# A second attention core with 32-column value tiles, a transposed output and denominators spread by a matmul

### What is the reference?

```python
q = (Q @ Wq.T + bq).reshape(b, l, NHEAD, D_HEAD)
k = (K @ Wk.T + bk).reshape(b, l, NHEAD, D_HEAD)
v = (V @ Wv.T + bv).reshape(b, l, NHEAD, D_HEAD)
scores = jnp.einsum('bqhd,bkhd->bhqk', q, k) / sqrt(D_HEAD)
attn = jax.nn.softmax(scores, axis=-1)
out = jnp.einsum('bhqk,bkhd->bqhd', attn, v).reshape(b, l, D_MODEL)
return out @ Wo.T + bo
# used as: x = x + tanh(g_xattn[1]) * xattn(layernorm(x), ctx, ctx)
```

### What was edited?

The second layer's core is a new function, `attention_core_cols`. Values are padded to 32 columns a head (16 values, a column of ones, 15 zeros) and are the stationary operand; the 128 columns of the transposed probabilities move. Four heads fill the 128 partitions of one slot, four slots one PSUM bank: the result stands transposed. ScalarE copies that bank to SBUF once a sequence, one matmul with a constant 0/1 matrix spreads each head's denominator over its 32 partitions, VectorE takes the reciprocal of the whole bank and multiplies. The stage that transposed the result is gone, and the output product runs over four slots of padded weights. Scores, maxima, shift, exponential, transposition and copy are as before, but KBD has two buffers instead of three, and the output one bank instead of two.

```diff
+    c[:, C_SUM:C_SUM + P] = t[:, None] == 32 * (t[None, :] // 32) + DH
...
+        def attention_core_cols(tag, QT, KT, V, AOT):
+                ER, PR, KR = 4, 2, 2
+                OS = sb_in(c, f"{tag}_OS", [P, 2, BANK])
+                RD = sb_in(c, f"{tag}_RD", [P, BANK])
...
+                O = PS[:, 6, :]
+                SUMS = PS[:, 7, :]
...
+                        def values(h):
+                            b, chunk = h // 2, h % 2
+                            pe.wait_ge(s_pt, h + 1)
+                            if chunk == 0 and b >= 1:
+                                pe.wait_ge(s_os, b)
+                            for n in range(8):
+                                rows, slot = slice(32 * (n % 4), 32 * (n % 4) + 32), 2 * chunk + n // 4
+                                ins = nc.tensor.matmul(O[rows, slot * P:(slot + 1) * P], V[:, b, 8 * chunk + n, :],
+                                                       PT[:, h % PR, n * P:(n + 1) * P], start=True, stop=True,
+                                                       skip_group_check=True)
+                            ins.then_inc(s_pv, 1)
+                        def sums(b):
+                            pe.wait_ge(s_os, b + 1)
+                            if b >= 1:
+                                pe.wait_ge(s_rd, b)
+                            nc.tensor.matmul(SUMS, CONST[:, C_SUM:C_SUM + P], OS[:, b % 2, :], start=True,
+                                             stop=True).then_inc(s_sum, 1)
+                        for h in range(STEPS + 4):
+                            if h < STEPS:
+                                scores(h)
+                            if 2 <= h < STEPS + 2:
+                                turn(h - 2)
+                            if 3 <= h < STEPS + 3:
+                                values(h - 3)
+                            if h % 2 == 1 and h >= 5:
+                                sums((h - 5) // 2)
...
+                        def recip(b):
+                            dve.wait_ge(s_sum, b + 1)
+                            if b >= 1:
+                                dve.wait_ge(s_ao, b)
+                            nc.vector.reciprocal(RD[:, :], SUMS).then_inc(s_rd, 1)
+                        def norm(b):
+                            dve.wait_ge(s_rd, b + 1)
+                            nc.vector.tensor_tensor(
+                                AOT[:, :, b * S:(b + 1) * S], OS[:, b % 2, :].rearrange("p (i s) -> p i s", s=S),
+                                RD[:, :].rearrange("p (i s) -> p i s", s=S), ALU.mult).then_inc(s_ao, 1)
+                        for h in range(STEPS + 7):
+                            if h < STEPS:
+                                largest(h)
+                            if h % 2 == 0 and h >= 6 and (h - 6) // 2 < B:
+                                recip((h - 6) // 2)
+                            if h < STEPS:
+                                shift(h)
+                            if h % 2 == 0 and h >= 6 and (h - 6) // 2 < B:
+                                norm((h - 6) // 2)
...
+                        def columns(b):
+                            act.wait_ge(s_pv, 2 * b + 2)
+                            if b >= 2:
+                                act.wait_ge(s_ao, b - 1)
+                            nc.scalar.copy(OS[:, b % 2, :], O).then_inc(s_os, 1)
+                        for h in range(STEPS + 4):
+                            if 2 <= h < STEPS + 2:
+                                copy(h - 2)
+                            if h % 2 == 1 and h >= 5 and (h - 5) // 2 < B:
+                                columns((h - 5) // 2)
+                            if h < STEPS:
+                                act.wait_ge(s_shift, h + 1)
+                                nc.scalar.activation(E[:, h % ER, :], E[:, h % ER, :], ACT.Exp,
+                                                     scale=DH ** -0.5).then_inc(s_exp, 1)
...
-            for name, shape in (("V", [P, B, NH, DH + 1]), ("KT", [P, KD, T]),
+            for name, shape in (("V", [P, B, NH, 32]), ("KT", [P, KD, T]),
...
-                    attention_core("l1a", QT, l1["KT"], l1["V"], AO, NH, causal=False)
-                transpose_all("l1a_ao", AO, ZT)
-                add_product("l1a_o", [(ZT, k) for k in range(KD)], WO, l1["BR"][:, 1, :], 1)
+                    attention_core_cols("l1a", QT, l1["KT"], l1["V"], AOT)
+                add_product("l1a_o", [(AOT, k) for k in range(4)], WO, l1["BR"][:, 1, :], 1)
```

More of the change, by code:

```diff
@@ L40 @@
 ROUTED = (2 * T + 8 * (SLOTS - 1)) // SLOTS
-C_IDENT, C_DECAY, C_COS, C_SIN, C_CAUSAL, C_LESS, C_HEAD, C_IOTA, C_END = (
-    0, 128, 256, 384, 512, 640, 768, 776, 792)
+C_IDENT, C_DECAY, C_COS, C_SIN, C_CAUSAL, C_LESS, C_HEAD, C_IOTA, C_SUM, C_END = (
+    0, 128, 256, 384, 512, 640, 768, 776, 792, 920)
 def shape_constants():
@@ L340, in _, with project @@
                         nc.scalar.copy(pair_target(dst, i), pair_bank(i, src.dtype)).then_inc(s_odd, 1)
-        def project(tag, W, sources, jobs_of, ones=None, loads=(), combine=None):
+        def project(tag, W, sources, jobs_of, ones=None, zeros=None, loads=(), combine=None):
             BLOCKS = T // BANK
@@ L408, in _ @@
                     if ones is not None:
-                        dve.wait_ge(s_one, 1)
+                        dve.wait_ge(s_one, 1 if zeros is None else 2)
                     for n in range(BLOCKS):
@@ L418, in _ @@
                         nc.gpsimd.memset(ones, 1.0).then_inc(s_one, 1)
+                    if zeros is not None:
+                        nc.gpsimd.memset(zeros, 0.0).then_inc(s_one, 1)
                     if combine is not None:
@@ L639, in _, with scores, turn, largest @@
                                                      scale=DH ** -0.5).then_inc(s_exp, 1)
+        def attention_core_cols(tag, QT, KT, V, AOT):
+            with ExitStack() as c:
+                ER, PR, KR = 4, 2, 2
+                KBD = sb_in(c, f"{tag}_KBD", [P, KR, 4, P])
+                E = sb_in(c, f"{tag}_E", [P, ER, 2 * BANK])
+                PT = sb_in(c, f"{tag}_PT", [P, PR, 2 * BANK])
+                NM = sb_in(c, f"{tag}_NM", [P, ER, 8])
+                OS = sb_in(c, f"{tag}_OS", [P, 2, BANK])
+                RD = sb_in(c, f"{tag}_RD", [P, BANK])
+                names_ = ("kbd", "s", "max", "shifted", "exp", "turned", "pt", "pv", "os", "sums", "rd", "ao")
+                (s_kbd, s_s, s_max, s_shift, s_exp, s_turn, s_pt, s_pv, s_os, s_sum, s_rd, s_ao) = (
+                    sem(f"{tag}_{n}") for n in names_)
+                bank = lambda h, half: PS[:, 2 * (h % 2) + half, :]
+                both = lambda h: PS[:, 2 * (h % 2):2 * (h % 2) + 2, :].rearrange("p u (g s) -> p (u g) s", s=P)
+                TP = PS[:, 4:6, :].rearrange("p u n -> p (u n)")
+                O = PS[:, 6, :]
+                SUMS = PS[:, 7, :]
+                STEPS = 2 * B
+                with nc.Block() as block:
+                    @block.gpsimd
+                    def _(pool):
+                        for h in range(STEPS):
+                            b, chunk = h // 2, h % 2
+                            if h >= KR:
+                                pool.wait_ge(s_s, h - KR + 1)
+                            nc.gpsimd.tensor_tensor(
+                                KBD[:, h % KR, :, :],
+                                KT[:, chunk, b * S:(b + 1) * S].rearrange("p (o s) -> p o s", o=1)
+                                .broadcast_to([P, 4, S]),
+                                CONST[:, C_HEAD:C_HEAD + 4].rearrange("p (h o) -> p h o", o=1)
+                                .broadcast_to([P, 4, S]),
+                                ALU.mult).then_inc(s_kbd, 1)
+                    @block.tensor
+                    def _(pe):
+                        def scores(h):
+                            b, chunk = h // 2, h % 2
+                            pe.wait_ge(s_kbd, h + 1)
+                            if h >= 2:
+                                pe.wait_ge(s_shift, h - 1)
+                            for half in range(2):
+                                rows = slice(64 * half, 64 * half + 64)
+                                ins = nc.tensor.matmul(bank(h, half), QT[rows, chunk, b * S:(b + 1) * S],
+                                                       KBD[rows, h % KR, :, :], start=True, stop=True)
+                            ins.then_inc(s_s, 1)
+                        def turn(h):
+                            pe.wait_ge(s_exp, h + 1)
+                            if h >= 1:
+                                pe.wait_ge(s_pt, h)
+                            for n in range(8):
+                                ins = nc.tensor.transpose(TP[:, n * P:(n + 1) * P],
+                                                          E[:, h % ER, n * P:(n + 1) * P], IDENT)
+                            ins.then_inc(s_turn, 1)
+                        def values(h):
+                            b, chunk = h // 2, h % 2
+                            pe.wait_ge(s_pt, h + 1)
```

(51 more changed lines are left out.)

### What does the profiler show before the change?

One profiled execution on the slowest core, in us unless ns is written; L12 is line 12 of the kernel. 1 busy time (PEld: TensorE's weight loads), 2 busy tenths in 40 slices (PEclk: granted clock), 3 DMA queues, 4 the chain that ended last, 5 costly groups with the idle time before them and its releaser, 6 DMA issues. The chain is left out here.

```text
span 1876.2 us, 31097 instructions
## 1 busy us (share of the span) xinstructions
PE 1451.0 (77%) x10025; PEld 1278.2 (68%) x10042; DVE 1119.4 (60%) x2506; ACT 878.5 (47%) x1869; POOL 681.0 (36%) x645
## 2 busy tenths in 40 slices
PE   1799981499999999758996379999666926354797
PEld 0457771499999999536786379999665812243586
DVE  6356633377777777446656247777452458776665
ACT  4244440477777777225542137777315326352321
POOL 2222104344545444523212604444531920205243
PEclk8899985699999999879987689999888968675899
DMA  8000004345655654210001416777210010001001
GB/s 287 1 1 1 1 10 186 106 185 217 235 188 227 228 187 187 83 53 1 1 1 34 151 35 213 235 226 229 77 45 27 1 50 1 19 10 53 0 1 46
DMA packets 75486, 179.95 MB, mean 96 GB/s; under 512 B 11697, under 2 KB 58033, under 8 KB 66177
## 3 DMA queue, kind: packets, MB, share of 16 engines
q1 hardware_dynamic: 56736, 149.91, 22.9%
q0 software_dynamic: 6144, 16.79, 2.8%
q10 hardware_dynamic: 12512, 12.06, 1.8%
HBM read 150.16 MB, written 28.57 MB: 95 GB/s over the span
## 5 line engine op out<-in xcount | busy, mean ns | idle before, releaser
L1386 POOL TENSOR_TENSOR l0m_e_DL<-l0m_e_DN,l0m_e_DH 128x256 fp32r<-128x256 f32 x184 | 200.0, 1088 | 219.4 <-ACT l0m_e_DH L1257 219.4
L1204 PE MATMUL PS<-l0m_e_CH,l0m_e_UH 128*128 128x256 f32 x736 | 211.3, 287 | 1.5 <-DVE l0m_e_CL L1345 1.5
L1204 PE MATMUL PS<-l0m_e_CH,l0m_e_UL 128*128 128x256 f32 x736 | 209.5, 285 | 0.0
L1204 PE MATMUL PS<-l0m_e_CL,l0m_e_UH 128*128 128x256 f32 x736 | 209.4, 285 | 0.0
L1317 DVE TENSOR_TENSOR l0m_e_UL<-l0m_e_U,l0m_e_UH 128x512 fp32r<-128x512 f32 x184 | 126.9, 690 | 45.8 <-ACT l0m_e_UH L1248 45.8
L1329 DVE SCALAR_TENSOR_TENSOR l0m_e_HR<-PS,l0m_e_BU,l0m_e_SG 128x256 f32<-128x256 f32 x184 | 89.1, 484 | 105.9 <-ACT l0m_e_SG L1265 104.7
L1386 POOL TENSOR_TENSOR l1m_e_DL<-l1m_e_DN,l1m_e_DH 128x256 fp32r<-128x256 f32 x92 | 94.3, 1026 | 153.5 <-ACT l1m_e_DH L1257 153.4
L1204 PEld LDWEIGHTS PS<-l0m_e_CH,l0m_e_UH 128*128 128x128 f32 x736 | 142.6, 194 | 1.9 <-ACT l0m_e_UH L1248 1.9
L1204 PEld LDWEIGHTS PS<-l0m_e_CL,l0m_e_UH 128*128 128x128 f32 x736 | 142.5, 194 | 0.0
L1204 PEld LDWEIGHTS PS<-l0m_e_CH,l0m_e_UL 128*128 128x128 f32 x736 | 142.4, 193 | 0.0
L1248 ACT CAST l0m_e_UH<-l0m_e_U 128x512 fp32r<-128x512 f32 x184 | 112.5, 612 | 57.3 <-PEq L1486 57.2
(11 more groups left out here) (455 smaller groups left out, 4528.3 us busy)
## 6 DMA issues: line engine op xcount, KB each, us to landing
l0m_e_U<-in_l_up SPq DMA_DIRECT2D x23, 2048.0 KB, 8.2
l0m_e_DN<-in_l_down SPq DMA_DIRECT2D x23, 1024.0 KB, 5.0
l1m_e_U<-in_l_up SPq DMA_DIRECT2D x23, 1024.0 KB, 7.0
l1m_e_DN<-in_l_down SPq DMA_DIRECT2D x23, 512.0 KB
rows_by_expert<-ZERO SPq DMA_DIRECT2D x1, 5888.0 KB, 27.0
l0m_e_ROW<-rows_by_expert SPq DMA_DIRECT2D x23, 256.0 KB, 5.0
results_by_expert<-l0m_e_Y ACTq DMA_DIRECT2D x23, 256.0 KB, 2.1
l1m_e_ROW<-rows_by_expert SPq DMA_DIRECT2D x23, 256.0 KB, 3.8
```

Of the source, the lines that this page charges most:

```text
L1204: ins = nc.tensor.matmul(hb(f)[:, a * SLOTS:(a + 1) * SLOTS], w[:, f % RING, k, a, :], x[:, j, k, :], start=(p == 0), stop=(p == len(passe ...
L1386: nc.gpsimd.tensor_tensor(DL[:, f % RING, :], DN[:, j, f, :], DH[:, f % RING, :].bitcast(F32), ALU.subtract).then_inc(s_dl, 1)
```

### How long did it take before?

| what | value |
|---|---|
| time, median of 3 (lowest to highest) | 1879.29 us (1878.68 to 1880.36) |
| profiled execution: its own time, its span | 1878.01 us, 1876.2 us |
| busy share of the span | PE 77%, PEld 68%, DVE 60%, ACT 47%, POOL 36% |
| second attention core | from about 850.0 us to 976.7 us |
| transposition of its result | to 983.7 us |
| output product, with the residual | to 999.0 us |
| 860 to 960 us (100 us) | PE busy 100.00, PEld 78.86, DVE 69.11, ACT 55.16, POOL 26.05; granted clock 1.00 |
| 1600 to 1640 us (40 us), another layer | PE busy 16.16; granted clock 0.67 |
| 1560 to 1600 us (40 us), another layer | PE busy 28.66; granted clock 0.97 |

### What did the forecast say?

The prediction took a once-a-sequence ring of waits through TensorE, VectorE and ScalarE to bound the new core: 202 us against 126.7 (+75), transposition stage -7.0, output product +14, together +82 us, so 1960 us, 8 times in 10 between 1938 and 1985.

### What happened to the run time?

Run time went up by 4.4%.

The changed kernel takes 1962.36 us (median of 9 runs) against 1879.49 us (median of 10): 1.0438 times as long, 95% interval 1.0426 to 1.0451, or 83 us more. One of the nine, at 2230.29 us, ran in a slow state and is left out of the ratio. The profiled execution took 1965.69 us, with a span of 1963.9 us.

The account below looks back on a forecast made before the run.

Parts of the forecast that it names:

- TensorE's limit falls, and what falls in its place: Second attention core: TensorE, never idle before at 7.56 us a sequence, gives way to a ring of waits, taken as 13.0 us.
- The reciprocal grows from 16 to 512 columns: VectorE, once a sequence: at 6.25 ns a column, from reciprocals of 8 and 128 columns, 512 columns take 3.35 us.
- Where it stands: Reciprocal between largest and shift; exponential waits for shift, both copies stand behind it, next values product waits: 11.4 to 12.6 us.
- the second link: Output bank copy on ScalarE, behind exponential and turned-tile copy; the next values product waits for it: about 0.6 us.
- The clock: TensorE about half idle in the ring; a stretch 40% busy was granted 0.67, so 13.0 us is taken.
- The terms of the ring: Largest 1.23, reciprocal 3.35, shift 1.2, exp 1.06, copies 1.01 and 0.6, scores 1.13, sums 0.85, values 0.5 to 1.7, handoffs 0.5 us.
- The forecast's 1990 us for a ring at half clock: Case in which TensorE runs at half clock in the core's ring: kernel total up to 1990 us.
- Column tiles: Values products on TensorE: 0.5 us if four column tiles run at once, 1.7 us if one after another.
- The sum: Core 21 + 169 + 12 = 202 us against 126.7; transposition stage -7.0, output product +14; together +82 us.
- The forecast's way to no slowdown: Wide reciprocal at copy rate, 0.7 us, output copy hidden: TensorE sets 108 us for the core, total 1868 us; faster 0.02.

### Why was the prediction right, and which of its terms were off?

The forecast was 1960 us (1938 to 1985) for a kernel that took 1879.49 us; the changed kernel took 1962.36 us. The main cause of the 83 us is a ring, a chain of waits through TensorE, VectorE and ScalarE that each sequence of the new core has to go round: a reciprocal of 512 columns (3.35 us) stands in front of the shift, and the copy of the single output bank stands behind the exponential that waits for this shift. Step by step:

- **TensorE's limit falls, and what falls in its place.** It was said that the old core was bound by TensorE at 7.56 us a sequence, and that the change would swap this for a ring through the engines. The ring is in the trace. Its period is 13.33 us in eight of twelve rings and 13.13 us on the average (13.0 forecast).
- **The reciprocal grows from 16 to 512 columns.** Put at 3.35 us from two narrower ones; it took 3.35 us, where the old core's, over 16 columns, took 0.25 us. With 4 of the 512 columns inverted, the other 508 reciprocals left out, the kernel took 1889.95 us, 72 us less: of the 5.21 us that a ring lost, 3.18 us are the reciprocal, and the rest goes with the clock, which stayed at 1.00. By the two widths, 172 ns for 4 columns and 3347 ns for 512, a column costs (3347 - 172) / 508 = 6.25 ns. The product of VectorE over 512 columns took 0.68 us, so the price is the operation's. The Trainium skill says in "VectorE: DVE Perf Modes", "First, the fixed hardware budget", that a reciprocal is an iterative division with a repeat count of 8; the trace shows the price of it, about 5 times that of the product (3.35 against 0.68 us), and not the count.
- **Where it stands.** The forecast put the loss in the order: the shift waits for the reciprocal, the exponential for the shift, and behind it on ScalarE stands the copy of the output bank that frees the bank for the next values product. That is the main cause of the measured time. With the reciprocal after the shift, and the same work on every engine, the kernel took 1909.18 us; with the bank copy one step earlier it took 1894.88 us. Opening the ring at either place brings back 53 or 67 of the 83 us. I had the second link too weak: written down before that run stood 9 us for it, because I took the values product to need the copy of the turned tile of the same step as well. It needs that of the step before.
- **The clock.** It was said that TensorE, about half idle, would run part of the ring at a lower clock. It did: over the middle of the core (178 us) TensorE was busy for 118.63 us, so one third idle, at a mean granted clock of 0.76. After 4.56 us of idle time a window in which TensorE was busy throughout had a granted clock of 0.50, the lower of the two levels (1.2 of 2.4 GHz), and scores took 2.08 instead of 1.13 us. With four repeated passes of the transpositions in the idle time, which is more work, the kernel took 1939.45 us, 23 us less. With five repeated passes it took 1960.49 us, about as long as with none, since they held up the copy behind them and slowed the first and last steps.
- **The terms of the ring.** The forecast had 11.4 to 12.6 us at full clock and went to 13.0 us for the clock, an addition of 0.4 to 1.6 us. Measured from start to start, values, sums and scores took 1.01, 2.01 and 2.12 us in the ring at half clock, against 0.57, 1.06 and 1.17 us with the narrow reciprocal, at full clock. That is 2.3 us for the clock, and leaves 11.0 us for the ring without it. So the work was put too high and the clock too low, and the two errors offset each other; that 13.0 us came so near is in part luck. The forecast's 1990 us for a ring at half clock does not come out of its own terms either: scores, sums and values doubled give about 1973 us with tiles at once and 2005 us in turn. Among the work only the sums were put well too low, at 0.85 us for 1.06 us at full clock. They were priced as four records of 256 columns at 214 ns; the old output product, 64 such records in 14.05 us, gives 220 ns for one, which would have made them 0.88 us.
- **Column tiles.** Left open between 0.5 us (four at once) and 1.7 us (in turn) for the eight values products. At full clock they took 0.58 us from their start (937.70) to that of the next scores (938.28), where the old form took 1.78 us by the same measure, from 915.66 to the scores at 917.44. The Trainium skill puts three tiles of 32 columns at once, each with 512 moving columns, at 2.38 times the speed of single ones ("TensorE: Matmul & The Clock Gate", Part 3). The trace is in keeping with it: 1.7 / 0.58 = 2.9 for four tiles with 128 moving columns, an estimate, as the 1.7 us is worked out from a full-width product's rate and no run did the tiles in turn.
- **The sum.** Core: 21 us to the step with the first reciprocal, 169 us of rings and 12 us at the end were forecast, 202 us in all; measured were 19.1, 168.9 and 18.4 us, 206.3 us in all. The 168.9 us are twelve rings of 13.13 us and a shorter last stretch of 11.3 us, so the match with 169 us is again part luck. The end was mis-sized: the last three reciprocals don't follow each other. The second waited 4.65 us, for values and sums at half clock, and the third 1.50 us, as its sums could start only when the second had read the single bank of sums. The transposition stage gave its 7.0 us; the output product with four slots for two cost 15.3 us instead of 14, as its first products came after 4.4 us of idle time.

Lines of the timeline before (the old reciprocal and the old values product) and of the timeline after (the second reciprocal from the end):

```profile
912.20 0.25 DVE L604 RECIPROCAL l1a_RD<-PS 128x16 f32<-128x16 f32 x1
...
915.66 1.86 PE L566 MATMUL PS<-l1a_V,l1a_PT 128*128 128x17 f32 x16
```

```profile
1048.99 3.36 DVE L761 RECIPROCAL l1a_RD<-PS 128x512 f32<-128x512 f32 x1 [4.65 <-PE PS L726]
```

The forecast's way to no slowdown was a core of 108 us, bound by TensorE, if the reciprocal were cheap and the bank copy hidden. With both made so, 4 of 512 columns inverted and the copy one step earlier, the core took 107.4 us, 6.37 us a sequence and bound by TensorE, and the kernel 1863.05 us, 0.9912 times the kernel before (0.9883 to 0.994). The mechanism of that rival was sound; its price for the reciprocal, 0.7 us, was not. The tile form of the values, with the sums that it needs, is thus a gain of 1.2 us a sequence (7.56 to 6.37 us), and the loss lies in denominators that stand along 512 columns and in the place of two instructions. With all 512 columns inverted, no run came under the kernel before: the best, with the early copy alone, is bound by VectorE at 8.46 us a sequence.

### What carries over to other kernels?

Count the columns of a reciprocal: 4 took 0.17 us, 16 took 0.25 us and 512 took 3.35 us. A layout that turns the result also turns its denominators. In the old core 128 queries lie on the partitions and a sequence has 16 denominators in each; here the queries lie along the columns, 512 of them, before the matmul spreads the denominators as well as after it. By the price per column, inverting them before they are spread would therefore save nothing; inverting them while the queries are still on the partitions would. This is an estimate: every reciprocal in these traces is over 128 partitions, and neither form was tried.

When a double-buffered pipeline gets a new instruction on an in-order engine, ask for each instruction behind it who waits for that one; a short copy put behind a late wait closed a ring over four instructions that have nothing to do with it. A wait list shows a closed ring as long waits on every engine of it; only opening it at one place tells which link matters, and where it is opened most of the loss comes back (53 to 72 of 83 us here), not just that link's duration.

### What was not expected of the hardware?

A TensorE that does 3.5 us more useless work a sequence finished the kernel 23 us earlier, because what followed ran at a granted clock of 1.00 instead of 0.50. The length of the idle stretch alone does not decide the clock. Idle stretches of 1.68 us between bursts left it at 1.00 in three variants (4 columns inverted, four repeated passes, five repeated passes), and after 4.56 us it was 0.50. But with the reciprocal after the shift the idle time before the values product was 1.81 us in two rings, and the sums behind it took 1.10 us in the one and 2.05 us in the next. At the end of the changed kernel's core, too, an idle stretch of 1.68 us was followed by sums of 2.08 us.
